# The scale row of the recurrence step behind both differences

### Which function is being tuned?

```python
def step(state, inp):
    r_t, k_t, v_t, w_t, a_t, kk_t = inp
    sa = jnp.einsum('bhij,bhj->bhi', state, -kk_t)
    state = w_t[..., None] * state + sa[..., None] * (kk_t * a_t)[:, :, None, :] + k_t[..., None] * v_t[:, :, None, :]
    norm = jnp.sqrt(jnp.mean(state * state, axis=-1, keepdims=True))
    state = state / (norm + EPS_STATE)
    o_t = jnp.sum(state * r_t[..., None], axis=-1)
    return (state, o_t)
```

### What does the change do?

In each step the scale row stood behind the subtraction of the first half (e == 0) and ahead of the second. Now it stands behind the subtraction of the second half. The instructions, their operands and their number are the same; only the order on VectorE changes.

```diff
                             for e in range(2):
                                 dve.wait_ge(T[e]["z"], t1)
                                 if e == 0:
                                     dve.wait_ge(S["wu"], t1)
                                 dve.tensor_tensor(rows8(zz, e), rows8(wu, e), rows8(zz, e), ALU.subtract).then_inc(T[e]["d"], 1)
-                                if e == 1:
+                                if e == 0:
                                     continue
                                 dve.wait_ge(S["rt"], t1)
                                 if jj == 0:
                                     dve.wait_ge(S["h"], it * 2 + g)
                                     dve.tensor_scalar(sring[:, 3, :], rt, LN_EPS, None, ALU.add).then_inc(S["sg"], 1)
                                 else:
                                     dve.wait_ge(S["h"], it * 2 + (g + 1))
                                     dve.scalar_tensor_tensor(sring[:, jj - 1, :], sring[:, (jj + 2) % RENORM, :], LN_EPS, rt,
                                                              ALU.mult, ALU.add).then_inc(S["sg"], 1)
```

### Where does the old version spend its time?

How to read it: one execution, slowest core, us unless ns; L and a number is a source line. 1 busy time by engine, 2 the same in 40 slices (tenths; PEclk the granted TensorE clock), 3 DMA queues, 4 the chain that set the end, 5 groups by cost and what they waited for, 6 DMA issues and landing times.

```text
span 2439.2 us, 47897 instructions
## 1 busy us (share of the span) xinstructions
PE 1925.3 (79%) x12321; PEld 1556.6 (64%) x12321; DVE 2187.4 (90%) x8800; ACT 1585.6 (65%) x5168; POOL 903.2 (37%) x1528
## 2 busy tenths in 40 slices
PE   5888888788888878888888878688887877344787
PEld 3555555455687867777777767677777767343555
DVE  6888887689619999999999999999999999999887
ACT  4878888577646665666666666666666565444776
POOL 0000000011105555555555555555555555555110
PEclk8999999699977787787877777987778777655899
DMA  5000000000000000000000000000000000000011
GB/s 183 17 17 22 17 21 23 3 1 1 1 1 1 1 1 1 1 1 1 1 1 1 1 1 1 1 1 1 1 1 1 1 1 1 1 1 1 1 35 35
DMA packets 14353, 25.02 MB, mean 10 GB/s; under 512 B 1280, under 2 KB 12032, under 8 KB 13824
## 3 DMA queue, kind: packets, MB, share of 16 engines
q1 hardware_dynamic: 14080, 21.97, 3.0%
HBM read 12.27 MB, written 4.19 MB: 7 GB/s over the span
## 4 chain that ended last, share of the span: by engine, by line
DVE 57%; issue 16%; PE 15%; ACT 6%; POOL 0%; DVEq 0%; POOLq 0%; ACTq 0%
DVE pn L1563 11%; DVE bank L1579 10%; DVE U L1620 8%; DVE xs L1551 5%; DVE bank L1568 5%; DVE kv L1612 4%; PE bank L282 3%; PE bank L267 2%; ACT prob L923 2%; PE bank L585 2%; DVE bank L1609 1%; PE bank L761 1%; DVE bank L1588 1%; DVE bank L1532 1%; PE bank L632 1%
## 5 line engine op out<-in xcount | busy, mean ns | idle before, releaser
L1748 POOL TENSOR_TENSOR wu<-U,stg 128x256 f32<-128x256 f32 x512 | 318.6, 622 | 682.2 <-DVE U L1620 682.2
L750 PE MATMUL bank<-U,ident 128*128 128x128 f32 x2048 | 464.2, 399 | 81.6 <-ACT go L1064 69.3
L750 PEld LDWEIGHTS bank<-U,ident 128*128 128x128 f32 x2048 | 426.7, 238 | 121.5 <-issue 90.6
L761 PE MATMUL bank<-stack,tm 128*128 128x64 f32 x1792 | 336.4, 374 | 145.7 <-ACT tm L994 137.2
L1213 ACT ACTIVATE xs<-U 128x128 f32<-128x128 f32 x1024 | 261.5, 302 | 275.5 <-DVE U L1620 271.6
L761 PEld LDWEIGHTS bank<-stack,tm 128*128 128x128 f32 x1792 | 325.6, 284 | 162.9 <-ACT tm L994 153.0
L1563 DVE TENSOR_REDUCE pn<-xs 128x16 f32<-128x256 f32 x1024 | 377.6, 408 | 0.6 <-issue 0.2
L1701 POOL TENSOR_TENSOR kv<-stg 128x256 f32<-128x256 f32 x513 | 318.7, 621 | 0.0
L1131 ACT ACTIVATE small<-pn 128x16 f32<-128x16 f32 x513 | 110.9, 216 | 295.0 <-DVE pn L1563 295.0
L735 PE MATMUL bank<-wcat,yT 128*128 128x224 f32 x1024 | 294.6, 447 | 2.5 <-issue 2.0
L1579 DVE TENSOR_TENSOR bank<-wu,bank 128x128 f32<-128x128 f32 x1024 | 292.0, 285 | 1.1 <-POOL wu L1748 0.8
(11 more groups left out here) (214 smaller groups left out, 3567.6 us busy)
## 6 DMA issues: line engine op xcount, KB each, us to landing
out_x<-x SPq DMA_DIRECT2D x8, 512.0 KB, 2.9
x<-in_x SPq DMA_DIRECT2D x1, 3584.0 KB, 17.7
Vs<-V SPq DMA_DIRECT2D x8, 384.0 KB, 4.6
Vs<-V SPq DMA_DIRECT2D x8, 288.0 KB, 3.3
lane<-in_lanes SPq DMA_DIRECT2D x8, 256.0 KB, 3.2
wcat<-in_wcat SPq DMA_DIRECT2D x1, 1792.0 KB, 13.2
wraw<-in_w_up SPq DMA_DIRECT2D x1, 1024.0 KB, 19.6
wraw<-in_w_down SPq DMA_DIRECT2D x1, 1024.0 KB, 11.4
```

The source lines that it names most:

```text
L750: last = pe.matmul(rsum.rearrange("p (t i) -> p t i", i=HD), ident[:, :], steps[:, :, :, j], start=(j == 0), stop=(j == HD - 1))
L761: last = pe.matmul(bank[3 + g][:, e * CH:(e + 1) * CH], tm[:, g * (PB // 2) + e, :, :].rearrange("p a c -> p (a c)"), stack[:, :], start=T ...
L1748: pool.tensor_tensor(ij(wu[:, :]), ij(U[:, half if j else 1 - half, (j - 1) % STEPS, :]), col(stg[:, half, j, TW, :]), ALU.mult).then_inc( ...
```

### What were the times without the change?

| | |
|---|---|
| median of 3 runs | 2438.33 us (2436.32 to 2439.18) |
| profiled execution, own time | 2441.28 us |
| its span | 2439.2 us |
| VectorE (DVE) busy | 2187.4 us, 90% |
| TensorE (PE) busy | 1925.3 us, 79% |
| ScalarE (ACT) busy | 1585.6 us, 65% |
| GpSimd (POOL) busy | 903.2 us, 37% |
| granted TensorE clock, mean | 0.815 |
| subtraction, line 1579 | 1024 times, mean 285 ns, idle before it 1.1 us in all |
| product with the scale row, line 1612 | 768 times, median 280 ns |
| scale row, line 1588 | 384 times, 169 to 183 ns |

### What did the forecast say?

It took the distance between starts of VectorE's instructions on the recurrence's chain as the bound. 0.04 us more in each of 512 steps is 20 us: 2438 + 20 = 2458, with a few microseconds besides; predicted 2459 us, 2448 to 2468.

### Did it help?

The edit cost 1.1% of the run time.

The changed kernel takes 2462.1 us (median of 4 runs, 2460.44 to 2466.43) against 2438.72 us before (4 runs, 2436.32 to 2439.18). The ratio is 1.0108, with a 95% interval of 1.0094 to 1.0122. Between the medians it is 23.4 us (1.0096); a ratio of 1.0108 would be 26 us. The forecast was 2459 us, 2448 to 2468.

What follows compares the result with a forecast made beforehand.

Steps and rivals of the forecast that it cites:

- The wait for ScalarE's root: State recurrence, first subtraction to scale row: about 0.08 of the 0.28 us is the root's lateness, gone after the change.
- The price of reading the row directly ahead: Product or reciprocal behind the scale row: starts 0.21 to 0.22 us after it, 0.04 after its end, instead of 0.09.
- The sum: First subtraction to first product: 0.39 + 0.21 = 0.60 us against 0.56, some 0.04 us more per step, 20 us over 512.
- a few microseconds: Steps with a residual addition ahead lose about 0.12 us; in a few others a small reciprocal fills the gap.
- The strongest way to be not slower: Reader starts at the scale row's recorded end, without the 0.04: 0.57 us, about 2441 us; within 0.2% given 0.10.

### Why was the prediction right, and which terms were mis-sized?

The main cause: the changed order puts the scale row (128x16) directly ahead of the instruction that reads it (its reader: a product, in every fourth step a reciprocal), on the same engine, and VectorE then stands for about 0.12 us until the row is readable. Before, the second subtraction filled that time. With the readers on the row that the step before had written, in the changed order, the kernel took 2407.9 us instead of 2462.1; the same edit in the order of before took 2442.9 us against 2441.1. So this dependence costs 54 us in the new order and nothing in the old one. Against it stands the wait for ScalarE's root, worth 33 us, that the change removed; the measured loss of 23 us is what is left of the two, with small terms on top.

**The wait for ScalarE's root.** The prediction said that 0.08 us of the distance from the first subtraction to the scale row was the root's lateness, invisible as idle time since the subtraction's record covers it, and that the change removes it. Right. With the root of the step before, which is always in time, the kernel before fell from 2441.1 to 2408.4 us, its reader 75 ns earlier per step; the changed kernel with the same root stayed at 2465.9 us, no faster than with its own. The profile charged this wait with 0.8 us in three places; taking it away gained 33 us.

**The price of reading the row directly ahead.** The prediction took it from a scale row and a copy of it behind the last step, 0.21 us from start to start, against 0.09 us for an independent instruction. Right: the reader started 206 ns behind the scale row in the mean of all steps, 35 ns behind the end of its record, and 88 ns behind its start with an older row. The Trainium skill, Perfetto Trace Analysis, section Per-engine timelines, describes a VectorE record as ending when the write is acknowledged, while the next instruction may begin its reads once the one ahead has finished executing. The traces agree: independent subtractions of 0.28 us start 0.20 us apart, and the reader starts 0.03 to 0.04 us behind the end of the scale row's 0.17 us. The Trainium skill, VectorE: DVE Perf Modes, section The DRAIN you can't avoid, reports a chain of copies in which "the semaphore costs nothing extra here". For rows this short the runs differ: the reader with its wait on the row directly ahead starts 0.12 us later than one without, and the measurement decides. No run kept the read and left out the wait, so the two are not taken apart.

**The sum.** The prediction had 0.60 - 0.56 = 0.04 us per step, and 20 us. Right for the ordinary step (37 to 43 ns in the mean). Measured over all steps it was 52 ns, 26.5 us over the recurrence; between the medians it was 23.4 us. The forecast of 2459 us, 21 us above the time before, lies 3 us short of the median and 5 to 6 us short of what the recurrence lost. Two terms make the rest. The first it named and called a few microseconds, of which the forecast took up one: in 56 of the 512 steps other VectorE work stands ahead of the subtractions, the root was in time before, and the loss is the whole 0.12 to 0.13 us. This raised the mean shift of the reader from about 39 to 47 ns, over 4 us in 512 steps. The second it didn't have: the first product that is released by the row directly ahead is recorded at 291 instead of 282 ns, and over all steps the second product follows the first 204 instead of 198 ns later. The sum behind them moves by the same 6 ns, 3 us in all. Some 2 us came back where the reduction waits for ScalarE's squares (from `xs` to the reduction 429 instead of 433 ns): the step is longer, and ScalarE's copies ahead of the squares cost less of it. Why the product takes longer is not shown; with the older row in the same order it was 277 ns.

**The strongest way to be not slower**, a reader that starts at the recorded end of the row, 0.57 us behind the subtraction, did not occur: it started 0.60 us behind it, 0.03 to 0.04 us after the recorded end. The steps with a root in time before would have lost even so, as their reader had started at 0.47 us.

### What carries over to other kernels?

On an engine that is never idle by the profile, look at distances between starts: both the wait that was removed (0.08 us) and the one that was made (0.12 us) lay mostly inside the records of short instructions, and the list of waits charged them with 0.8 and 0.3 us, where kernels that leave them out took 33 and 54 us less. (These kernels scale with an older factor, so this is the price of the waits and not a gain that can be had as it is.) Put an independent instruction between a short producer and its reader, and reorder only when the work that moves away is not the one that fills that gap. Here the second subtraction did two jobs in the old order, and what still cost time there was the root's lateness, not the place of the scale row.

### What was not expected of the hardware?

A wait that is removed can come back in part at another engine: with the wait for ScalarE's root gone VectorE's reader came 75 ns earlier, but the step became only 64 ns shorter. In the fifth step of a block of eight ScalarE's squares of the new U start only behind its copies (1.09 us for two); in two such steps read from the traces the copies ended 0.44 us behind the start of the new U before and 0.53 us behind it then. And an instruction that had to wait for what it reads had a longer record for the same work: the product behind the scale row 291 ns against 282, the reciprocal behind it 257 against 249, and the scale row itself 180 ns where it waited for the root and 171 to 172 where it did not. Why is not shown.
